# GpSimd's multiplications and subtractions of weights issued in pieces of 512 columns

**Trace summary.** How to read it: one execution, slowest core, us unless ns; L and a number is a source line. 1 busy time by engine, 2 the same in 40 slices (tenths; PEclk the granted TensorE clock), 3 DMA queues, 4 the chain that set the end, 5 groups by cost and what they waited for, 6 DMA issues and landing times. The chain is left out here.

```text
span 1208.5 us, 21728 instructions
## 1 busy us (share of the span) xinstructions
PE 1103.8 (91%) x8124; PEld 616.3 (51%) x8124; DVE 761.5 (63%) x1312; ACT 566.9 (47%) x823; POOL 383.8 (32%) x258
## 2 busy tenths in 40 slices
PE   6899999999999999899899999989977795999990
PEld 3345555555555555345545544544543443877770
DVE  5745777677677778746735743753676832777765
ACT  6655565555655654225413522531532330677660
POOL 2002333333333335244603710730520372111220
PEclk9899999999999999899999999999999997999996
DMA  8001111111111050059932870840001034999938
GB/s 315 1 18 33 37 35 52 35 36 50 35 52 35 35 172 2 0 174 265 308 109 77 280 218 1 273 155 0 25 11 53 2 132 172 338 391 401 366 113 318
DMA packets 48770, 154.79 MB, mean 128 GB/s; under 512 B 9227, under 2 KB 9483, under 8 KB 41552
## 3 DMA queue, kind: packets, MB, share of 16 engines
q1 hardware_dynamic: 43600, 149.35, 36.2%
q0 software_dynamic: 5120, 4.76, 1.2%
HBM read 129.41 MB, written 37.75 MB: 138 GB/s over the span
## 5 line engine op out<-in xcount | busy, mean ns | idle before, releaser
L84 PE MATMUL psum<-xT_hi,split 128*128 128x512 f16 x768 | 235.2, 383 | 9.3 <-PEq L829 4.8
L395 POOL TENSOR_TENSOR ksb<-fneg,ksb 128x512 f16<-128x512 f32 x64 | 74.2, 1159 | 282.6 <-ACT ksb L451 282.6
L84 PE MATMUL psum<-xT_lo,split 128*128 128x512 f16 x384 | 147.1, 383 | 0.0
L84 PEld LDWEIGHTS psum<-xT_hi,split 128*128 128x128 f16 (+1 forms) x768 | 75.8, 99 | 102.1 <-issue 12.3
L211 POOL TENSOR_TENSOR split<-stage,split 128x1024 f16<-128x1024 f32 (+1 forms) x20 | 50.3, 2520 | 208.1 <-ACT split L217 203.9
L84 PE MATMUL psum<-Wk_hi,c_hi 128*128 128x512 f16 x256 | 98.9, 386 | 10.5 <-ACT Wk_hi L427 8.8
L84 PEld LDWEIGHTS psum<-xeT,split 128*128 128x128 f16 x1536 | 90.9, 100 | 17.4 <-issue 17.1
L84 PE MATMUL psum<-Wk_hi,c_lo 128*128 128x512 f16 x256 | 98.8, 386 | 0.0
L84 PE MATMUL psum<-Wk_lo,c_hi 128*128 128x512 f16 x256 | 97.5, 385 | 0.0
L84 PE MATMUL psum<-Wv_hi,c_hi 128*128 128x512 f16 x256 | 97.2, 380 | 0.0
L84 PE MATMUL psum<-Wv_hi,c_lo 128*128 128x512 f16 x256 | 97.0, 379 | 0.0
(11 more groups left out here) (252 smaller groups left out, 2368.4 us busy)
## 6 DMA issues: line engine op xcount, KB each, us to landing
craw<-in_ctx SPq DMA_DIRECT2D x32, 512.0 KB, 3.2
w_sb<-in_w SPq DMA_DIRECT2D x16, 1024.0 KB, 7.4
xbuf<-zero SPq DMA_DIRECT2D x8, 1152.0 KB, 7.4
xe<-xbuf SPq DMA_DIRECT2D x32, 288.0 KB, 6.6
stage<-in_qk_codes SPq DMA_DIRECT2D x16, 512.0 KB, 5.8
stage<-in_qk_scales SPq DMA_DIRECT2D x64, 128.0 KB, 6.1
w_sb<-in_w SPq DMA_DIRECT2D x16, 512.0 KB, 8.0
ybuf<-zero SPq DMA_DIRECT2D x8, 1024.0 KB, 9.5
```

The lines of the kernel that those rows point to most:

```text
L84: ins = pe.matmul(out, lhs(a, c), rhs(b, c), start=(k == 0), stop=(k == len(passes) - 1))
L395: pool.tensor_tensor(ksb[:, par, 1, t, :], fneg[:, t, :], ksb[:, par, 0, t, :], ALU.subtract).then_inc(k_lo, 1)
```

**Timings so far.**

| quantity | value |
|---|---|
| time, median of 3 runs | 1213.38 us (1210.99 to 1214.47) |
| time of the profiled execution | 1210.21 us |
| its span | 1208.5 us |
| TensorE (PE) busy | 1103.8 us (91%) |
| VectorE (DVE) busy | 761.5 us (63%) |
| ScalarE (ACT) busy | 566.9 us (47%) |
| GpSimd (POOL) busy | 383.8 us (32%) |
| GpSimd multiplication L204, 128x1024 f32, x16 | 2549 ns each |
| GpSimd multiplication L204, 128x2048 f32, x8 | 4518 to 4526 ns each |
| GpSimd subtraction L211 and L232, 128x2048, x11 | 4069 to 4150 ns each |
| GpSimd addition L959, 128x512 f32, x8 | 1278 ns each |

**Task.**

```python
def _mxfp4_matmul(x, codes, scales, block_size=BLOCK):
    w = codes * jnp.repeat(scales, block_size, axis=0)
    return x @ w
...
q = _mxfp4_matmul(x, wq_codes, wq_scales) + bq
k = _mxfp4_matmul(x, wk_codes, wk_scales) + bk
v = _mxfp4_matmul(x, wv_codes, wv_scales) + bv
...
scores = jnp.einsum('bqhd,bkhd->bhqk', q, k) / jnp.sqrt(jnp.float32(HEAD_DIM))
attn = jax.nn.softmax(scores, axis=-1)
out = jnp.einsum('bhqk,bkhd->bqhd', attn, v).reshape(B, S, NUM_HEADS * HEAD_DIM)
return _mxfp4_matmul(out, wo_codes, wo_scales) + bo
...
x = x + _L0_xattn_ref(...)   # stage A
x = x + _L0_attn_ref(...)    # stage B
x = x + _L0_ffn_ref(...)     # stage C
```

**Modification.** Each of these GpSimd instructions becomes a run of instructions on slices of 512 columns, issued one after the other; only the last one signals. A 1024-column instruction becomes two, a 2048-column one four. The subtractions of the context and of the keys in stage A (L390, L395) stay as they are.

```diff
+PIECE = 512
...
+def in_pieces(eng, out, in0, in1, op):
+    flat = [ap if len(ap.shape) == 2 else ap.rearrange("p c n -> p (c n)") for ap in (out, in0, in1)]
+    for i in range(0, flat[0].shape[1], PIECE):
+        ins = eng.tensor_tensor(*(ap[:, i:min(i + PIECE, flat[0].shape[1])] for ap in flat), op)
+    return ins
...
     def multiply(self, pool, n, par, load):
         pool.wait_ge(self.loaded[par], load * self.PER_LOAD)
-        pool.tensor_tensor(self.raw[par], self.raw[par], self.scale[par], ALU.mult).then_inc(self.multiplied, 1)
+        in_pieces(pool, self.raw[par], self.raw[par], self.scale[par], ALU.mult).then_inc(self.multiplied, 1)
...
-        pool.tensor_tensor(self.lo[par], self.raw[par], self.hi[par], ALU.subtract).then_inc(self.lo_ready, 1)
+        in_pieces(pool, self.lo[par], self.raw[par], self.hi[par], ALU.subtract).then_inc(self.lo_ready, 1)
...
 def split_low(pool, c, n):
     pool.wait_ge(c["w_hi"], C_WEIGHTS.index(n) + 1)
-    pool.tensor_tensor(c["w"][n][1], c["raw"][n], c["w"][n][0], ALU.subtract).then_inc(c["w_lo"], 1)
+    in_pieces(pool, c["w"][n][1], c["raw"][n], c["w"][n][0], ALU.subtract).then_inc(c["w_lo"], 1)
```

**Effect.** The edit saved 1.5% of the run time.

The changed kernel takes 1196.12 us (median of 4 runs, 1193.80 to 1197.03) against 1213.93 us for the kernel before (4 runs, 1210.99 to 1217.35): a ratio of 0.9849, 95% interval 0.9819 to 0.9880. The profiled execution took 1195.34 us, span 1193.6 us, which is 14.9 us less than the span before.

What follows compares the result with a forecast made beforehand. The prediction took stage B to be bound by TensorE. It summed 6 to 8 us from heads, perhaps another microsecond from stage A's end and a 1 us charge to about -7 us: 1206.5 us, range 1200.5 to 1212.5.

Steps and rivals of the forecast that it cites:

- VectorE waits for the end of the instruction, and is let in between pieces that follow at once: VectorE stands until the GpSimd instruction it met ends; pieces shorten that from 2133 ns, or over 4 us, to about 1159 ns.
- The strongest way to a slower kernel: VectorE not let in between pieces, caught behind the same chain made longer by 0.2 to 0.5 us; kernel ends near 1217 us.
- The term for the heads: Stage B, 8 heads where TensorE waits for transposed probabilities: 0.8 to 1.0 us gained on each, 6 to 8 us.
- The excess of 17 us: Stage B, VectorE's step before the transposes: about 1.07 us too long on each of 16 heads; more than half would go.
- The term for the end of stage A: End of stage A, where one cast took 2033 ns beside 227 ns elsewhere: may give another microsecond.
- The charge of 1 us for key subtractions queued behind the multiplications: Key subtractions on GpSimd queue behind the first multiplications: 1 us lost.
- The 13 us of added GpSimd time: Pieces cost GpSimd more than whole instructions, about 13 us over all, nearly all inside its idle time.

**Why the prediction was right in its cause and wrong in its size.**

The forecast was 1206.5 us, 1200.5 to 1212.5, against 1213.4 before; the measured time is 1196.12 us against 1213.93. The direction was right, the gain was 17.8 us by medians where about 7 were forecast, and the time lies outside the range.

**The main cause** of the gain is that VectorE no longer stands behind a whole GpSimd instruction. The costliest of these meetings were at heads 14 and 15, where a plain weight subtraction of 2048 columns (4.07 us) began 0.33 us before VectorE's last softmax step: that step took 4.02 us on both heads and takes 1.10 us now, and TensorE's waits for it went from 2.19 and 4.57 us to 0 and 1.66. Between the values of head 13 and those of head 15 the kernel gained 5.8 of the 14.9 us by which the profiled span shrank. With only the plain subtractions of stage C in pieces (`split_low`), these two among them, the kernel took 1204.21 us against 1214.50. With nothing in pieces and the two subtractions merely begun after VectorE's step, that step took 0.43 us and the kernel 1205.63 us: the meeting cost, not the length of GpSimd's work, which in the full change even grew by 13.8 us.

**That VectorE waits for the end of the instruction, and is let in between pieces that follow at once,** was right. At the end of stage A three steps on 128 columns took 1.13, 2.03 and 2.12 us behind subtractions of 2048 and 1024 columns, and 0.58, 1.06 and 1.14 us behind pieces of about 1.13 (eight in 9.06 us). The strongest way to a slower kernel, that VectorE would not be let in, did not occur. The Trainium skill, page "SBUF — State Buffer", section "Who interferes with whom", says that a VectorE instruction with two SBUF inputs contends with a GpSimd instruction that reads SBUF, over ports that are an exclusive lock, and that one with at most one SBUF input, outside the two-port modes, does not. The traces fit both: VectorE's subtraction of two SBUF tiles took 0.43 us when GpSimd began after it and 4.02 us when GpSimd had begun just before, and the transposes, which have one input, kept their 3.09 us for eight beside a whole subtraction. The cast at the end of stage A has one input too and was caught (2.03 us); in which mode it ran, no trace shows.

**The term for the heads,** 8 waits x 0.8 to 1.0 = 6 to 8 us, came out at 8.1 us, by luck: the eight waits were not alike. The excess of 17 us had been spread as a mean of 1.07 us over 16 heads, and that more than half of it would go was right (the mean of the step fell from 1.50 to 0.86 us). The timeline shows 3.6 us of excess on each of heads 14 and 15, 1.4 us on heads 0, 3, 4, 7, 8, 11 and 12, and next to nothing on the rest. Of the 8.1 us, heads 14 and 15 gave 5.8 and the other fourteen 2.3. On three of the eight heads where TensorE waited (2, 6 and 10) the step caught was another one, the shift of the scores behind a multiplication (2.02 to 2.08 us), and these three lost 2.0 us together; heads 3, 7 and 11 gained 2.9, as forecast, and 1.4 came on heads 1, 5, 9 and 13, where TensorE had shown no wait.

**The term for the end of stage A,** "another microsecond", is the step that failed most: it was 4.0 us. The profile before had already shown 1.8 us of excess in the cast alone, and the two steps beside it had excess as well. VectorE's three steps shrank by 2.5 us (5.28 to 2.78), and these steps lead to the normalization that TensorE waits for: its longest wait there went from 4.9 to 2.4 us, and the mean granted clock from 478 to 512 us rose from 0.90 to 0.95, which is worth 0.05 x 34 = 1.7 us; the forecast had no term for the clock. With the subtractions of dequantized weights alone in pieces, the gain here was 3.8 us and the clock 0.95; with the multiplications alone it was 0.5 us and the clock 0.90.

**What was not in the sum:** 1.2 us in the router, where another meeting lay. A VectorE step of 128x32 took 3.15 us behind the last plain subtraction (4.07 us) and takes 0.24 now; the stretch from the first router step to the first scatter went from 24.35 to 23.11 us, and to 23.09 with the plain weights alone in pieces. Another 1.1 us lies between head 15 and the router and behind the scatter, and 0.4 us before the first diagonal step of stage A; for these no cause is shown. The clock behind head 15 (0.83 before, 1.00 after) is not one: it falls again later, and up to the router its mean is 0.91 in both kernels.

**The charge of 1 us for key subtractions queued behind the multiplications** was not paid: with the multiplications alone in pieces the stretch from the first diagonal step to head 0 was 0.5 us shorter, not longer. The 13 us of added GpSimd time were sized rightly (13.8) and hidden, as forecast.

**The multiplications** were not valued apart in the forecast. Alone in pieces they made the kernel 1210.44 us, ratio 0.9967 (0.9945 to 0.9989). The medians of the three parts sum to 10.3 + 7.5 + 4.1 = 21.9 us against 17.8, and their profiled spans to 8.2 + 5.7 + 0.9 = 14.8 against 14.9; with intervals of about 3 us on either side of each part, neither sum shows whether the parts add up. On heads 2, 6 and 10, though, they work against each other. VectorE of the full change on head 6, in order of time (L1135 is the shift, L1142 the division by the sum, L1146 the step before the transposes):

```profile
673.12 0.63 DVE L1135 TENSOR_TENSOR scores<-scores,smax 128x256 f32<-128x256 f32 x1
...
674.93 1.46 DVE L1142 TENSOR_TENSOR scores<-scores,srec 128x256 f32<-128x256 f32 x1
678.54 1.49 DVE L1146 TENSOR_TENSOR p<-scores,p 128x256 f16<-128x256 f32 x1 [2.15 <-ACT p L1023]
```

One stall of about 1.65 us (the shift took 2.08 us before, and 0.42 where it meets nothing) became three: the shift is early, but the two later steps (1.46 and 1.49 us, 0.42 to 0.44 before) are caught by pieces, and TensorE's wait on heads 6 and 10 grew from 1.00 to 1.79 and 1.80 us.

What stays open is also the last 2.9 us between the medians (17.8) and the two profiled spans (14.9). The start of stage A alone, which the change does not touch, moved by -1.7 to +1.5 us between the profiled executions, with mean clocks of 1.00 to 0.94 up to 84 us, so single profiles do not settle it.

**What to carry to other kernels.**

When a VectorE step takes several times what the same shape takes elsewhere, look in the timeline for a GpSimd instruction that began just before it, and value each meeting by itself and by the wait of the engine behind it: a mean over all calls hid two meetings that made 5.8 of 14.9 us. Cutting the GpSimd instruction bounds each wait by one piece, at a cost that an idle GpSimd does not feel. Where the meeting comes at a known place, starting the whole instruction after the step is at least as good (6.8 us against 5.8 on the two heads here; the whole kernels, 1205.63 and 1204.21 us, are equal within their intervals), and needs one wait for each instruction.

**What the runs showed that was not expected.**

- A shorter wait can create others: with pieces, a step that never met GpSimd (425 ns in the kernel before) averaged 620 ns, because VectorE arrived earlier.
- A wait of TensorE can cost more than itself: after idling 4.57 us the granted clock was 0.83 to 0.85 over the next 10 us (half speed for some 3.4 us), after 0.98 to 1.66 us it was 1.00. A stretch that is spared can come back: behind head 15 the clock fell later for twice as long, and the mean up to the router was 0.91 in both kernels.
- A step with one SBUF input is caught too: at the start of stage B a scalar addition on 128x4 (the second half of a normalization) took 1.38 us beside GpSimd's memset of `pT` (1.80 us), in the kernel before and after alike, and 0.17 us elsewhere. The page of the Trainium skill named above, "SBUF — State Buffer", section "Who interferes with whom", lists this operation among those that can enter a two-port mode and then contend with GpSimd. The trace shows that the step waited; in which mode it ran, it does not show.
